# VectorE's order in each half: U2 of V, U2 of yT and the reciprocal ahead of the low parts of V and x

## What was changed

In the list of VectorE, for every half, U2 of V and U2 of yT now stand ahead of the low part of V of the pair before, and the reciprocal stands between them and that low part; the low part of x follows it, as before, and then the low part of P. No instruction is added, taken away or resized, and the semaphores that each one waits for stay the same.

```diff
                 if there(r, k + 1) and there(r, k - 1):
                     y_c12_add(r, k + 1)
-                if there(r, k - 1):
-                    v_rest_low(r, k - 1)
                 if there(r, k):
                     v_u2_add(r, k)
                 if there(r, k + 2):
                     y_u2_add(r, k + 2)
+                if there(r, k - 1):
+                    divide(r, k - 1)
+                    v_rest_low(r, k - 1)
                 if there(r, k + 4):
                     x_lo_part(r, k + 4, A11, A12, 1, x_lo_a)
                 if there(r, k - 1):
-                    divide(r, k - 1)
                     p_low(r, k - 1)
                 if there(r, k):
                     v_u3_c22(r, k)
```

## What the kernel has to compute

```python
def _L0_gnn_ref(feature, graph, weight, wq, wk):
    output = jnp.einsum('bni,io->bno', feature, weight)
    q = jnp.einsum('bni,io->bno', feature, wq)
    k = jnp.einsum('bni,io->bno', feature, wk)
    alpha = jnp.einsum('bno,bmo->bnm', q, k)
    alpha = jnp.maximum(alpha, 0.0) * (graph != 0).astype(alpha.dtype)
    alpha = jax.nn.softmax(alpha, axis=1)
    return jnp.einsum('bnm,bmo->bno', alpha, output)
x = _layernorm(x + _L0_gnn_ref(x, adj, L0_gnn_weight, L0_gnn_wq, L0_gnn_wk), axis=-1)
# x (128, 128, 512) float32, adj (128, 128, 128) int32, three weights (512, 512)
```

## Where the time went without the edit

| what | value |
|---|---|
| time, median of 3 runs | 888.24 us |
| profiled execution's own time | 888.39 us |
| its span in the trace | 886.6 us |
| TensorE matmuls busy | 847.9 us (96%) |
| VectorE busy | 741.6 us (84%) |
| ScalarE busy | 635.8 us (72%) |
| GpSimd busy | 667.3 us (75%) |
| TensorE busy from 70 to 450 us | 376.64 us of 380 |
| granted TensorE clock from 70 to 450 us | 1.00 |

### One profiled run, no edit

The page is one execution under the profiler, slowest core; times in us unless marked ns, Lnnn a source line. Parts: engine busy times, 40 slices in busy tenths (PEclk is TensorE's granted clock), DMA queues, the critical chain, the costliest instruction groups (busy, mean ns, idle before and its releaser), DMA issues.

```text
span 886.6 us, 20059 instructions
## 1 busy us (share of the span) xinstructions
PE 847.9 (96%) x5824; PEld 813.9 (92%) x5824; DVE 741.6 (84%) x1819; ACT 635.8 (72%) x1659; POOL 667.3 (75%) x714
## 2 busy tenths in 40 slices
PE   7669999999999999999999999999999999999994
PEld 4669999999999999999999999999999999999993
DVE  6858888898888889888888988888888888889874
ACT  5536777777777777777777777777777777777666
POOL 6767887787788778778877877887787788777531
PEclk9879999999999999999999999999999999999998
DMA  5132343433434343334434333443433444343223
GB/s 198 45 108 76 133 155 114 149 124 119 131 135 154 110 151 124 117 123 144 154 107 153 124 114 126 144 154 106 153 124 112 134 138 154 106 155 126 82 81 118
DMA packets 54586, 112.52 MB, mean 127 GB/s; under 512 B 4257, under 2 KB 12449, under 8 KB 54433
## 3 DMA queue, kind: packets, MB, share of 16 engines
q1 hardware_dynamic: 54272, 111.69, 38.1%
q10 hardware_dynamic: 288, 0.52, 0.2%
HBM read 78.64 MB, written 33.55 MB: 127 GB/s over the span
## 4 chain that ended last, share of the span: by engine, by line
PE 73%; DVE 16%; issue 5%; ACT 3%; DMA 1%; POOL 1%; DVEq 0%; SPq 0%; POOLq 0%; ACTq 0%
PE banks L238 63%; PE banks L364 10%; DVE yt L722 3%; DVE v_lo L677 3%; DVE vt L680 2%; DVE yt L680 2%; DVE xo_lo L677 2%; ACT wy_hi L465 1%; DVE neg_max L786 1%; DMA wkt_raw<-in_wkt 1%; DVE masked L680 0%; DVE wy_lo L677 0%; DMA raw<-in_xt 0%; POOL xo_lo L952 0%; DVE masked L761 0%
## 5 line engine op out<-in xcount | busy, mean ns | idle before, releaser
L238 PE MATMUL banks<-xo_hi,m_hi 128*128 128x256 f32 x896 | 254.0, 283 | 9.7 <-DVE m_lo L677 5.5
L238 PE MATMUL banks<-xo_hi,m_lo 128*128 128x256 f32 x896 | 253.1, 283 | 0.0
L238 PE MATMUL banks<-xo_lo,m_hi 128*128 128x256 f32 x896 | 253.1, 283 | 0.0
L952 POOL TENSOR_TENSOR xo_lo<-raw,xo_hi 128x768 fp32r<-128x768 f32 (+1 forms) x124 | 183.3, 1479 | 2.0 <-ACT xo_hi L409 2.0
L238 PEld LDWEIGHTS banks<-xo_hi,m_hi 128*128 128x128 f32 x896 | 170.4, 190 | 13.1 <-issue 6.3
L238 PE MATMUL banks<-wy_hi,xo_hi 128*128 128x384 f32 x512 | 174.2, 340 | 7.8 <-POOL wy_lo L952 5.2
L952 POOL TENSOR_TENSOR wy_lo<-yt,wy_hi 128x384 fp32r<-128x384 f32 (+2 forms) x96 | 104.6, 1090 | 98.3 <-ACT wy_hi L470 70.6
L238 PE MATMUL banks<-wy_hi,xo_lo 128*128 128x384 f32 x512 | 174.0, 340 | 0.0
L238 PE MATMUL banks<-wy_lo,xo_hi 128*128 128x384 f32 x512 | 173.2, 338 | 0.0
L238 PEld LDWEIGHTS banks<-xo_lo,m_hi 128*128 128x128 f32 x896 | 170.2, 190 | 0.0
L238 PEld LDWEIGHTS banks<-xo_hi,m_lo 128*128 128x128 f32 x896 | 170.1, 190 | 0.0
(11 more groups left out here) (99 smaller groups left out, 1943.8 us busy)
## 6 DMA issues: line engine op xcount, KB each, us to landing
raw<-in_xt SPq DMA_DIRECT2D x64, 512.0 KB, 3.3
x_in<-in_x SPq DMA_DIRECT2D x64, 512.0 KB, 4.1
out_y<-x_in SPq DMA_DIRECT2D x63, 512.0 KB, 3.0
adj_in<-in_adjt SPq DMA_DIRECT2D x64, 128.0 KB, 2.1
wqt_raw<-in_wqt SPq DMA_DIRECT2D x4, 256.0 KB, 5.5
w_raw<-in_w SPq DMA_DIRECT2D x1, 1024.0 KB, 9.8
wkt_raw<-in_wkt ACTq DMA_DIRECT2D x2, 256.0 KB, 4.6
wkt_raw<-in_wkt SPq DMA_DIRECT2D x2, 256.0 KB, 7.4
```

The source lines that it names most:

```text
L238: last = nc.tensor.matmul(to, lt[:, c, :], rt[:, c, :], start=opens and c == n == 0, stop=c == 1 and n == 2, skip_group_check=not opens)
L952: return nc.gpsimd.tensor_tensor(lo, whole, hi.bitcast(F32), ALU.subtract)
```

## A guess before measuring

TensorE was taken to bound the steady part. Of the 0.43 us wait, 0.25 us returns at the attention product, leaving about 0.18 us in 31 pairs of halves, nearly 6 us: 888.2 - 6 = 882.5 us as written, range 877 to 888.5.

## On the chip

About level: a run takes 0.27% less time than it did.

| | before | after |
|---|---|---|
| time, median of 11 runs each | 888.64 us | 886.37 us |
| ratio of after to before | | 0.9973, 95% interval 0.9965 to 0.9982 |
| TensorE busy from 70 to 450 us | 376.64 us | 377.60 us |
| mean from one attention product to the next, to an odd half | 13.18 us | 13.04 us |
| the same, to an even half | 12.70 us | 12.80 us |

The change makes the kernel 2.27 us faster, 0.27%; 5.7 us had been forecast. The three rows on attention products come from the starts of its first matmul on TensorE's timeline, for the attention products 6 to 55 counted from 0; a half is called odd or even by that number here. Of the profiled executions intervals are compared here and not spans: the one of after is the slowest of its 11 runs (888.47 us), and it was already 1.89 us behind at a matmul ahead of the first attention product (60.87 us, against 58.98 us before).

A forecast was written before the change was run, and what follows sets the result against it.

The forecast's parts named there:

- the sign: Whole kernel: faster by over 0.2%, chance 0.74; within 0.2% 0.14; slower by over 0.2% 0.12.
- the mechanism: TensorE's 0.43 us wait for U2 of V goes; 0.25 us returns at the attention product, in 31 pairs of halves.
- what bounds: Steady part: TensorE's matmuls follow one another at full granted clock, with nearly one stop left per two halves.
- U2's wait goes: S3 of V: U2 moves 0.87 us ahead, more than the 0.43 us wait; about 13.5 us shed if nothing else bound.
- where the gain is given back: Attention product: free to start at 423.42, it waits 0.25 us for P's low part.
- when P's low part ends: VectorE, behind the low parts of V and x: 0.41 us later, at 423.67 instead of 423.26.
- 0.18 us per two halves kept: Per pair of halves: 0.43 - 0.25 = about 0.18 us stays, in 31 pairs, nearly 6 us.
- the other halves take up the shift: In the halves without the wait for U2 of V, VectorE has idle time to take up the shift; no size given.

## Looking back

### Why the sign and the mechanism were right and the gain too large

**The measured outcome and its main cause.** The kernel became 2.27 us faster (888.64 to 886.37 us) because TensorE's stall, once in two halves (a half is the step that brings one pair of graphs forward, and the pattern repeats every two), was moved rather than removed. Before, it waited at a product of V for U2 of V, a sum that VectorE makes; that stall cost 0.50 us per two halves. After, it waits at the attention product for the low part of P (the softmax is split into a high and a low part, and the low one is VectorE's); that one costs 0.46 us. The yardstick is the changed kernel with the low part of x moved behind the low part of P: it has neither stall, takes 25.38 us for two halves, where the kernel before takes 25.88 and the changed one 25.84, and runs in 872.83 us. So the change could have been worth 0.50 us per two halves and kept 0.04. From the second attention product to the 58th of 64 the trace shows 724.64 us before and 723.39 us after, 1.25 us less.

**Right: what bounds, and that U2's wait goes.** The forecast took TensorE, with one wait left per two halves, as the bound, and said that U2 of V, moved ahead by a 0.87 us step, would end that wait. The 30 waits for it are gone from the trace of after. TensorE's granted clock from 70 to 450 us is 1.00, the higher of its two levels, before and after, so the clock is no part of the difference.

**Right: where the gain is given back.** The forecast said that the attention product would come to wait for P's low part, since the reciprocal can't come earlier and the low parts of V and x now stand between the two. There are 27 new waits for it. Making P's low part later by two more additions (0.79 us) made two halves 0.79 us longer and the kernel 910.99 us, and taking the low part of x out of its way took the wait away: two runs, in both directions, that show this wait to be the one that counts.

**Right by two errors that cancel: when P's low part ends.** The forecast had it end 0.41 us later, from 0.39 us for the low part of x and 1.10 us for P's. Measured were 0.89 us from start to start and 0.60 us, and the end 0.31 us later; most of the 0.10 us between the two is that the low part of V started 0.08 us after the reciprocal's start and not at its end. The sum of the two steps is the same, by luck, because a stretch moved from one to the other. Before, GpSimd's difference on tile xo_lo (from 422.10 us, 0.75 us) ran beside VectorE's low part of P; after, it runs beside VectorE's low part of x (424.09 us, 0.97 us instead of 0.41), and P's takes 0.60 us with nothing beside it. The Trainium skill, in "SBUF — State Buffer", section "Who interferes with whom", says that a VectorE instruction with two SBUF inputs contends with a GpSimd instruction that reads SBUF, and that the order of issue decides which of them is blocked. The traces agree: GpSimd's difference started first in both cases (422.10 against 422.16 us, 423.60 against 424.09 us) and VectorE's step was the long one (1.10 against 0.60 us, 0.97 against 0.41 us), though no run here took GpSimd's instruction away to prove it.

**Wrong: 0.18 us per two halves kept; 0.04 was.** The forecast took the new wait, at the attention product, for 0.25 us, subtracted it from the old one of 0.43 us, as the profile shows idle time, and multiplied by 31, which is 5.6 us (it wrote nearly 6; 888.2 - 6 would be 882.2 and not 882.5). The step that failed is the new stall's size: 0.46 us and not 0.25. The old one cost 0.50 us and not 0.43. Both prices can be read from start to start, where one matmul of 256 columns usually follows the other in 0.12 us (425.12 and 425.24 us after). After the change the attention product starts 0.47 us behind the matmul in front (425.24 to 425.71), 0.35 more than usual, and the matmul behind it 0.33 us later (426.04) where 0.23 is usual: 0.35 + 0.10 = 0.45 us. Before, the product that waited starts 0.51 us behind the one in front (420.06 to 420.57), and the next 0.23 us later: 0.39 + 0.11 = 0.50 us. The lines of before:

```profile
420.06 0.28 PE L238 MATMUL banks<-xo_hi,m_lo 128*128 128x256 f32 x1
...
420.80 0.28 PE L238 MATMUL banks<-wr_lo,xo_hi 128*128 128x256 f32 x1
...
423.74 0.19 PEld L364 LDWEIGHTS banks<-v_hi,p_hi 128*128 128x128 f32 x1
...
424.09 0.40 PE L364 MATMUL banks<-v_lo,p_hi 128*128 128x512 f32 x1
```

The attention product did start 0.15 us earlier against VectorE's sum C21 of the half before, close to the 0.18 us expected, but two misses cancel in that: P's low part ended 0.10 us earlier than forecast, and the product starts 0.13 us behind that end (425.58 to 425.71), where the forecast allowed nothing. What the forecast did not count at all lies behind the product: a matmul that has waited costs more than its wait. Without a stall its weight load starts 0.11 us ahead of it, beside the matmul in front (423.74 and 423.85 us before); after the stall load and matmul start together (both 425.71 us), the matmul takes 0.49 instead of 0.40 us, and the one behind it comes 0.10 us later than usual. These 0.10 us fall behind the point at which the forecast stopped counting, so they went into the even halves, which grew from 12.70 to 12.80 us, while the odd ones fell from 13.18 to 13.04. Thus 0.15 - 0.10 leaves 0.05 us, where 0.04 was measured. In the kernel before, the stall had the same cost behind it, but it lay ahead of the attention product and so was inside the interval from which the forecast started. The Trainium skill, in "TensorE: Matmul & The Clock Gate", section "Architectural detail: the array is 16× 32×32, not 1× 128×128", says that TensorE's queue can pull weight loads ahead of matmuls in flight. The 0.11 us of the unstalled load agree.

**Right: the other halves take up the shift.** The forecast said that VectorE has idle time there. The even halves have no wait at the attention product after the change, and they kept their 12.80 us when P's low part was made 0.79 us later still. The early reciprocal seems to help there: with it alone put back behind the low part of x the kernel took 898.04 us, the even halves' P came later and VectorE fell 0.55 to 0.8 us behind. But most of the 11.7 us that this run lost on the changed kernel, 8.4 us, comes from every second odd half being 0.60 us longer than the others; in these a mask of VectorE's takes 0.87 us and not 0.29, with a GpSimd step starting just ahead of it, and TensorE stops at a product of V or of yT besides. So of the three steps moved, U2 of V ends the old stall (alone: 882.86 us); how much the early reciprocal is worth without that stretch stays open.

**Not forecast: the end.** The last halves, from the 58th attention product to the last, take 63.74 us instead of 64.52, 0.78 us less: there the reciprocal no longer stands behind a low part of V that waits 1.33 us for ScalarE. The same stretch took 63.62 us with the low part of x moved besides, where the reciprocal is early too, and 64.76 and 64.84 us in the two runs with the reciprocal late (with P's low part made later it was 64.89 us, the early reciprocal notwithstanding). With the 1.25 us above that is 2.03 us of the 2.27 measured; the rest is not accounted for.

### What to carry to other kernels

When a step is moved ahead on an engine that feeds a saturated one, list every result of that engine that the saturated one waits for and give each its slack: the step that lets the old one go pushes the next one back, here by almost all of the gain. Read the price of a TensorE stall from start to start and not from the idle column: the distance from the matmul in front, less the usual one, plus what the next matmul comes later. Here that is 0.35 + 0.10 = 0.45 us, where the difference of two periods gave 0.46 and the idle column showed 0.19. Of the steps between two deadlines, put those that nobody waits for behind both: moving one low part of x gave 13.5 us more than the whole change.

### What had not been expected of the hardware

VectorE's two-input steps on SBUF tiles have no fixed duration: 0.41 or 0.97 us for a 128x256 difference, 0.60 or 1.10 us for the two halves of P's low part, 0.29 or 0.87 us for a mask of 128x128, each the same instruction on the same shape within one kernel or between two orders of it. The long ones lie beside GpSimd work that started first. With U2 of V alone moved, a difference of under 0.1 us between two starts went with the kind: in 12 odd halves GpSimd's step began 0.05 to 0.07 us behind the mask, the mask took 0.29 us and GpSimd's step 0.82 to 0.85 us; in the 13 others it began between 0.04 us ahead and 0.01 us behind, the mask took 0.85 to 0.88 us and GpSimd's step 0.73 to 0.75 us. This gave two kinds of odd halves in turn, 12.71 or 12.72 us and 13.00 to 13.48 us, from the same operations in the same order.
